# Cross attention: weighted products of two steps placed together, and the second step's scores split around a maxima chunk

### What does this kernel compute?

```python
Q = (q_in @ qw + qb).reshape(Bq, Lq, H, DH)
K = (k_in @ kw + kb).reshape(Bq, Lk, H, DH)
V = (v_in @ vw + vb).reshape(Bq, Lk, H, DH)
scores = jnp.einsum('bqhd,bkhd->bhqk', Q, K) / np.sqrt(DH).astype(np.float32)
attn = jax.nn.softmax(scores, axis=-1)
out = jnp.einsum('bhqk,bkhd->bqhd', attn, V).reshape(Bq, Lq, D)
return out @ ow + ob
```

### What does the change do?

Cross attentions only. The 13 steps of a unit are put into groups of two (the last group has one). In a group TensorE now issues: the scores of the first step; its first two chunks; the first half of the second step's scores; the group's third chunk, if it has one; the second half of the scores; the turn of finished maxima; the weighted products of both steps of the group before. ScalarE copies turned maxima after the exponentials of the group's last step. The numbers of chunks, scores and products are the same, and so are all buffers. `first_chunk` gives the six groups of two within a unit 2, 3, 2, 3, 2 and 3 chunks, and the single step 1, as long as chunks are left.

```diff
+        groups_of_steps = [range(u * tiles + t, u * tiles + min(t + 2, tiles))
+                           for u in range(units if cross else 0) for t in range(0, tiles, 2)]
...
-                def scores_t(n):
+                def scores_t(n, halves=(0, 1)):
                     u, t = n // tiles, n % tiles
-                    if t == 0:
+                    if t == 0 and halves[0] == 0:
                         pe.wait_ge(neg_loaded[u % 2], 32 * (u // 2 + 1))
                     rows = keys_of(t)
-                    for hp in range(2):
+                    for hp in halves:
...
-                for n in range(steps + 2):
+                weighed = 0
+                for group in groups_of_steps:
+                    n, last = group[0], group[-1]
+                    firsts = list(range(first_chunk[n], first_chunk[last + 1]))
+                    scores_t(n)
+                    for m in group:
+                        if m > tiles and m % tiles == 2:
+                            turn_heads((m - 2) // tiles - 1)
+                    for c in firsts[0:2]:
+                        phase_a(c)
+                    if last > n:
+                        scores_t(last, (0,))
+                    for c in firsts[2:]:
+                        phase_a(c)
+                    if last > n:
+                        scores_t(last, (1,))
+                    for m in group:
+                        for v in maxima_turned(m):
+                            turn_maxima(v)
+                    for m in range(weighed, n):
+                        weighted(m)
+                    weighed = n
+                if cross:
+                    for m in range(weighed, steps):
+                        weighted(m)
+                for n in range(0 if cross else steps + 2):
                     u, t = n // tiles, n % tiles
                     if n < steps:
                         scores_t(n)
...
-                    for v in maxima_turned(n):
-                        rows_of_maxima(v)
+                    if cross and (t % 2 or t == tiles - 1):
+                        for m in range(n - t % 2, n + 1):
+                            for v in maxima_turned(m):
+                                rows_of_maxima(v)
+                    if not cross:
+                        for v in maxima_turned(n):
+                            rows_of_maxima(v)
```

### What did one profiled run look like?

How to read it: one execution, slowest core, us unless ns; L and a number is a source line. 1 busy time by engine, 2 the same in 40 slices (tenths; PEclk the granted TensorE clock), 3 DMA queues, 4 the chain that set the end, 5 groups by cost and what they waited for, 6 DMA issues and landing times. The chain is left out here.

```text
span 2348.7 us, 42241 instructions
## 1 busy us (share of the span) xinstructions
PE 2102.7 (90%) x15756; PEld 981.8 (42%) x15810; DVE 1575.8 (67%) x4767; ACT 1308.0 (56%) x2668; POOL 137.2 (6%) x131
## 2 busy tenths in 40 slices
PE   7988999889999898888879889998899998988887
PEld 5543444443444443333345434444434444433333
DVE  5265884557772569999533668746587724799995
ACT  1344577353776526788413436763547665177774
POOL 1002000030000100000000120000300002000000
PEclk9999999999999899999899999999999998999889
DMA  3002220002200020110010031100032000101100
GB/s 159 1 1 46 41 43 2 29 18 48 49 18 1 10 40 14 23 30 17 2 39 0 2 64 33 33 2 29 17 52 45 17 1 18 32 17 28 24 16 7
DMA packets 14340, 62.81 MB, mean 27 GB/s; under 512 B 5664, under 2 KB 5792, under 8 KB 11040
## 3 DMA queue, kind: packets, MB, share of 16 engines
q1 hardware_dynamic: 14112, 59.86, 11.9%
HBM read 14.47 MB, written 0.52 MB: 6 GB/s over the span
## 5 line engine op out<-in xcount | busy, mean ns | idle before, releaser
L1020 DVE TENSOR_REDUCE maxima<-ps 128x1 f32<-128x801 f32 (+3 forms) x656 | 579.6, 920 | 137.6 <-PE ps L871 96.4
L1152 ACT ACTIVATE shared<-ps 128x512 f32<-128x512 f32 (+1 forms) x960 | 521.3, 597 | 206.5 <-PE ps L918 204.8
L1380 DVE MAX8 ctx<-ps 128x8 f32<-128x100 f32 (+1 forms) x2048 | 381.6, 253 | 28.4 <-PE ps L1273 27.0
L310 PE MATMUL ps<-ident 128*128 128x512 bf16 x1060 | 299.7, 395 | 16.2 <-issue 8.7
L1508 ACT ACTIVATE shared<-ps 128x512 f32<-128x512 f32 (+1 forms) x416 | 247.5, 601 | 67.3 <-PE ps L1309 48.8
L937 PE MATMUL ps<-shared,values 128*32 128x256 f32 (+1 forms) x3328 | 267.7, 394 | 0.0
L918 PE MATMUL ps<-q_stack,k_room 99*128 99x256 bf16 (+1 forms) x1504 | 236.5, 278 | 3.2 <-ACT shared L1152 1.3
L1495 ACT ACTIVATE shared<-ps 128x512 bf16<-128x512 f32 (+1 forms) x344 | 205.9, 599 | 36.4 <-PE ps L1300 36.3
L1273 PE MATMUL ps<-k_room,q_stack 96*128 96x400 bf16 (+1 forms) x512 | 167.4, 352 | 50.1 <-DVE ctx L1380 49.5
L871 PE MATMUL ps<-k_room,q_stack 96*128 96x512 bf16 (+2 forms) x768 | 189.5, 335 | 5.6 <-DVE maxima L1020 2.7
L918 PEld LDWEIGHTS ps<-q_stack,k_room 99*128 99x128 bf16 (+1 forms) x1504 | 111.2, 99 | 179.0 <-ACT shared L1152 113.8
(11 more groups left out here) (255 smaller groups left out, 2660.5 us busy)
## 6 DMA issues: line engine op xcount, KB each, us to landing
k_room<-k_room SPq DMA_DIRECT2D x80, 300.2 KB
k_room<-k_parts SPq DMA_DIRECT2D x120, 100.1 KB
weights<-in_weights SPq DMA_DIRECT2D x1, 5187.0 KB, 17.5
shared<-shared SPq DMA_DIRECT2D x16, 300.2 KB
ctx<-in_ctx SPq DMA_DIRECT2D x2, 1601.0 KB, 6.9
shared<-in_rope SPq DMA_DIRECT2D x2, 1601.0 KB, 6.8
q_stack<-neg_rows SPq DMA_DIRECT2D x192, 3.0 KB
shared<-k_parts SPq DMA_DIRECT2D x24, 100.1 KB
```

What stands on the lines that cost most here:

```text
L310: pe.matmul(ps[:, bank, :], ident16[:, :], ident16[:, :].unsqueeze(1).to_broadcast([P, 4, P]), start=True, stop=True)
L1020: dve.tensor_reduce(dst, src, AX.X, ALU.max).then_inc(max_done, 1)
L1152: e = act.activation(probs[n % 4][0:rows, 2 * hp:2 * hp + 2, :], src, ACT.Exp, scale=SCALE)
L1380: m = dve.max(candidates[:, u % 2, r, at:at + 8], ps[:, n % 3, k:QUARTERS[quarter][1]:pieces])
```

### What were the times without the change?

| what | value |
|---|---|
| time, median of 3 runs | 2356.93 us (2353.64 to 2359.74) |
| the profiled execution | 2350.97 us, its span 2348.7 us |
| mean granted TensorE clock | 0.957 |
| PE / DVE / ACT / POOL busy | 2102.7 / 1575.8 / 1308.0 / 137.2 us |
| PE busy, 280 to 330 us (first cross attention) | 49.72 of 50 us, granted clock 1.00 |
| DVE and ACT busy there | 40.39 and 35.60 us |

### What happened to the run time?

Slower: a run takes 1.3% more time than it did.

The changed kernel takes 2388.18 us (median of 4 runs, 2385.51 to 2389.03) against 2357.05 us before; the ratio is 1.0131 (95% interval 1.0113 to 1.0148). It is 1.3% slower. The profiled spans are 2383.5 and 2348.7 us.

What follows compares the result with a forecast made beforehand. TensorE was taken to set the pace while chunks are left, exponentials afterwards. Units 1.4 us longer, 27 of them, add 38 us to 2357.05: predicted 2395 us, range 2350 to 2412.

Steps and rivals of the forecast that it cites:

- the main mechanism: Cross attention groups with three chunks: the third waits for the first's banks, 3.67 us a group against 3.25; slower 0.75.
- the stretches with chunks: Cross attention units with chunks left: each 1.4 us longer, about 6.7 units in four runs, 27 x 1.4 = 38 us.
- the sum: Three groups with three chunks and small changes elsewhere make a unit 1.4 us longer; 27 units give 38 us.
- Groups with three chunks, 3.67 us against 3.25, 0.42 more: Third chunk can't start before 2.02 us, while TensorE is there at 1.35; the group takes 3.67 us against 3.25.
- Groups with two chunks: the saving of the passages is eaten by the wait for the exponentials: Second half of next scores can't start before 1.60 us; TensorE, there at 1.35, idles 0.25, so the saving is gone.
- A passage between chunks or scores and the weighted products costs about 0.24 us both ways: Going to the products costs 0.09 us, coming back about 0.15; 0.24 a group of two steps, 1.5 a unit.
- The maxima's rows come later, so that TensorE's 12.7 us of waiting for their DMA could grow by some us: Maxima's rows are turned later in their group; TensorE's 12.7 us wait for that DMA could grow by some us.
- Where no chunks are left the exponentials bound a step at 1.08 us in either order: Cross attention steps after the last chunks: exponentials, 1.08 us a step, bound them in either order.

### Why the change made the kernel slower, and which steps of the prediction held

**The main cause.** With the products of two steps placed together, the third chunk of a group of two steps has too little work of TensorE between itself and the first chunk, whose PSUM banks it needs. VectorE begins 0.54 us after a chunk's start and takes 0.99 us for its maximum, 1.53 us together, and the third chunk starts 1.59 us after the first. TensorE stands there 0.51 us and longer (36.2 us before third chunks in all; before all chunks it was 39.8, and 3.4 before the change), and groups with three chunks took 4.12, 3.71 and 3.73 us where the same steps took 3.64, 3.26 and 3.54 before. With the third chunk moved behind the products, so that its wait was gone (and with it, once in an attention, the turn of the last unit's maxima), the kernel took 2353.5 us, 0.9994 of the time of before (0.9982 to 1.0006); it had been 2388.2. The second cause, smaller, is the late turn of the maxima: with that put back for all units but the last, the kernel took 2374.0 us. With both put right, the turn for all units, it took 2350.9 us, 0.9985 of the time of before (0.9971 to 1.0000).

**The prediction in short** was 2395 us, slower with a chance of 0.75; measured 2388 us. The direction and the main mechanism held. That the size came out is partly luck. The forecast had 38 us for the stretches with chunks. They lost 43.1 us, but 13.8 of that is the late turn, which the sum left out, so what the sum counted was about 29 us. Another 8.1 us were gained where no chunks are left, where the forecast had nothing. Sizes too large by 9 us and two missing terms of +14 and -8 us met at 35 us, the difference of the profiled spans (the medians differ by 31).

- *Groups with three chunks, 3.67 us against 3.25, 0.42 more.* The forecast had the third chunk start 2.02 us after the group's first scores; its own terms, 0.45 + 0.54 + 0.99, make 1.98, and in the group shown it was 2.04 (305.90 to 307.94). Held for the plain one, steps 6 and 7: 3.71 against 3.26. In steps 2 and 3, where finished heads are turned as well, it was 4.12 against 3.64. In the group of steps 10 and 11 the loss was only 0.19, because there the kernel before waited already: VectorE's five small operations on finished maxima had delayed the next one. Sum of the three: 1.12 us, where 1.26 was forecast.
- *Groups with two chunks: the saving of the passages is eaten by the wait for the exponentials.* Held: 2.96 and 2.95 us against 2.91. The second half of the scores can't start before the exponential of the step before has emptied its bank.
- *A passage between chunks or scores and the weighted products costs about 0.24 us both ways.* Held nearly: two steps' products in one run take 1.01 us, one alone 0.57 to the next scores, so 0.13 us are saved there, and 0.09 where a chunk in a row holds 0.34 and one ahead of products 0.43. The products use float32 weights of 128x32 in four column tiles, chunks and scores bf16 weights of 96x128 and 99x128. The Trainium skill, TensorEngine Tiling (Array Packing), Key Properties, says that changing the tiling mode drains TensorE; these gaps of 0.13 and 0.09 us agree with that, though no run here parts the change of tiles from the change of type.
- *The maxima's rows come later, so that TensorE's 12.7 us of waiting for their DMA could grow by some us.* Mis-sized, and left out of the sum. That wait grew to 37.4 us (idle time of the matmuls and of the weight loads added; the matmuls' part is 11.7 us in 24 times, and it had been nothing). It cost 0.6 us at the first scores of a unit, since the turn moved behind the second half of the scores and ScalarE's copy behind the exponentials of the second step. With the turn and the copy put back for all units but the last, the kernel took 2374.0 us: 14 us. Without it a unit lost 1.24 us (21.89 against 20.65), where the sum had 1.4; with it, 1.83.
- *Where no chunks are left the exponentials bound a step at 1.08 us in either order.* Wrong. The length of two exponentials in the timeline, 1.08 us, holds the end of the second one; in a row they start every 0.50 us, as the timeline after shows:

```profile
412.37 9.01 ACT L1180 ACTIVATE shared<-ps 128x512 f32<-128x512 f32 x18 [0.38 <-PE ps L921]
```

  ScalarE can do a step in 1.00 us. TensorE had held it at 1.11 (0.54 for scores, 0.57 for products), and with products in pairs a step takes 0.99. TensorE can run ahead here because the scores of every second step go to the PSUM banks that the chunks have left (`score_bank` in the kernel), so they need not wait for the exponentials of the step just before. The last unit took 14.50 us where it had taken 15.86. This is where pairing pays.
- *Nothing was said of the last unit's maxima.* In the old order TensorE stood 2.10 us for them and in three of four attentions ran at the lower clock after that, a step taking up to 1.98 us for 1.11. In the changed order TensorE stands 1.09 us before the first scores that use the chunks' banks and 0.41 us before the turn, and no clock fell. Behind the chunks the attention whose clock had not fallen before gained 1.18 us, from pairing alone; the three others gained 2.05 to 2.43. With the early turn put back for the last unit too, the kernel took 2381.2 us against 2374.0 without: 7 us hang on this one place.

Together: 43.1 us lost in the first 88 steps of the four attentions, 8.1 us gained behind them. The forecast had 38 and 0.

**Busy shares would have misled.** Before, PE was busy 49.72 of 50 us from 280 to 330 us, in the first cross attention, and that time still held passages that could be saved. In the stretch without chunks the windows before and after are:

```profile
390.00:400.00 10.00, 9.83 (x107) 4.15 (x106) 0.43 (x2) 9.32 (x19) 0.00 (x0) 1.00 0.01 2
```

```profile
410.00:420.00 10.00, 9.93 (x120) 5.49 (x121) 0.43 (x2) 9.62 (x21) 0.00 (x0) 1.00 0.01 2
```

PE is 98 and 99% busy for 107 and 120 matmuls, while PEld goes from 4.15 to 5.49 us. The Trainium skill, Trainium Kernel Development and Optimization, Performance Expectations, says that busy time of pipelined matmuls is a bad measure of how close a kernel is to its bound and that of the weight loads a good one. The trace agrees for PE here; PEld moves the right way but too far, 32% up for 14% more loads. From 280 to 330 us it hardly moves, 21.87 to 21.43 us, while the matmuls fell from 465 to 432 and PE's busy time from 49.72 to 45.39 us. The time of a step says more than either.

**What stays open.** With the products of two steps apart again and the rest of the change kept, early turn included, the kernel took 2385.4 us. The third chunk then had no wait (TensorE stood 2.7 us before all chunks), but scores waited for the exponentials instead (16.4 us, where it had been 3.2), and most groups with three chunks took 3.55 us, where the kernel before has 3.26. So the pairing of the products is not by itself the cause: it costs where it uncovers a wait, and this order without it uncovers another, as a group's second scores come late. That ScalarE's timing is the whole of this last case is read from the trace and was not tried apart. The run with the third chunk moved also put the two halves of the second step's scores together; in the kernel with the products apart the split cost at most 0.04 us a group by the timeline, so it is taken to be small, but no run changed it alone.

### What carries over to other kernels?

Before putting two like pieces of TensorE work together to save passages, ask what each piece was covering: the run between two users of one PSUM bank must be as long as the reader's start delay and its own time, here 0.54 + 0.99 us and 0.06 more. If it becomes too short, move the second user behind the joined work; this gave back 34.7 us, as much as the change had lost. And count a turn or a store that moves to the end of a bigger group as late by that group, also where it seems small: it was 14 us here. If the pieces are put apart again, look at what their new places leave uncovered: that kernel took 2385.4 us.

### What did the runs show of the hardware?

A single wait of TensorE of 2.10 us was followed by a stretch at half of the full clock in three of four cross attentions before the change (a mean granted clock of 0.64 over 4 us); with waits of 1.09 and 0.41 us in its place no such stretch followed. The other kernels bear this out. A single wait of 2.10 to 2.22 us stood there in three of them (the early turn for all units, alone, with the third chunk last, and with the products apart), and the clock fell behind it in 2, 3 and 4 of their four attentions. In the two others the longest wait was 1.21 us (the third chunk last) and 1.09 us (the early turn for all units but the last), and it fell in none. Together: 12 of 16 with the long wait, 0 of 12 with shorter ones. Whether it is the longest wait or the sum of them that counts, these runs do not part, as the two went down together. The Trainium skill, TensorE: Matmul & The Clock Gate, Part 1, describes a gate that gives 1.2 GHz when TensorE has been idle and 2.4 GHz when it has been busy; the trace agrees with the two levels. The same wait of 2.10 us in the first attention before the change had no such stretch behind it, so the wait alone does not decide it.
